# Mixture-of-experts stage: weights loaded at changes of expert, rows requested earlier, biases through TensorE, and a gather that adds

### What does this kernel compute?

```python
h = layernorm(x)                        # 1024 rows of 1024
logits = h @ W_gate + b_gate            # 8 experts
top2 = the two largest logits of a row
y[e] = relu(h @ W_e[e] + b_e[e])        # needed only for the rows that chose e
x = x + tanh(g_ffn[0]) * (y[first] + y[second]) / 2
```

### What was edited?

Weights and rows: the load of a unit has a condition, whether the slot's owner is another than that of the slot before; where it isn't, the raw weights in SBUF stay, and the split into high and low parts is made from them again. The rows of slot j + 1 are requested ahead of the weights of slot j. Biases: all eight are loaded once, split into high and low parts, and enter PSUM by two products with a one-hot column per slot; ScalarE makes the ReLU straight from PSUM, and VectorE's addition is gone. Clearing of the slots moves to the start of the program, as copies of x. Routing: logits are made with the gate's weights stationary and 512 rows moving, and turned back; counting products are in bf16; the statistics of x are taken in the stage before. End: eight gathers, then eight gathers that add in the DMA, and one addition to x for each tile.

```diff
+            for i in range(0, NS, NT):
+                n = min(NS - i, NT) * P
+                sp.dma_start(slots[i * P:i * P + n, :], a["x"].rearrange("b s d -> (b s) d")[0:n, :]).then_inc(s_clear, 16)
+            sp.wait_ge(s_clear, 16 * math.ceil(NS / NT))
...
+                    for t in range(TB):
+                        i = TB * b + t
+                        dve.wait_ge(s_xa, i + 1)
+                        dve.bn_stats(stats[:, i, 0:6], X[:, i, 0:512])
+                        dve.bn_stats(stats[:, i, 6:12], X[:, i, 512:1024]).then_inc(s_xst, 1)
...
-    norm_vector, norm_gpsimd = norm_steps(k, "e")
+    norm_vector, norm_gpsimd = norm_steps(k, "e", counted=True)
...
+    def logits(pe, b):
+        pe.wait_ge(s_cpa, TB * (b + 1))
+        pe.wait_ge(s_cpv, TB * (b + 1))
         for kc in range(KD):
-            ins = pe.matmul(bank[4][:, t * E:(t + 1) * E], HT0[t % 2][:, kc, :], wg[:, kc, :], start=kc == 0,
-                            stop=kc == KD - 1)
+            ins = pe.matmul(bank[4 + b][0:E, :], wg[:, kc, :], HT0[b][:, kc, :], start=kc == 0, stop=kc == KD - 1)
         ins.then_inc(s_lgp, 1)
...
-            sp.wait_ge(s_zero, 1)
-            sp.dma_start(Hs.rearrange("(n p) d -> p n d", p=P), bc(y[0][:], 1, NS)).then_inc(s_clear, 16)
+            sp.wait_ge(s_bz, 1)
+            for row in (0, 32):
+                sp.dma_start(be[row:row + E, :], a["be"]).then_inc(s_be, 16)
             sp.wait_ge(s_owner, 1)
 
-            def weights(j, e):
+            def weights(j, e, other):
                 for u in range(NU):
                     if j:
                         sp.wait_ge(s_wlo, NU * (j - 1) + u + 1)
-                    sp.dma_start(raw[:, 2 * u:2 * u + 2, :], a["we"][e, :, 2 * u:2 * u + 2, :]).then_inc(s_raw[u], 16)
-                    if j and u == 2:
-                        middle(j - 1)
+                    sp.dma_start(raw[:, 2 * u:2 * u + 2, :], a["we"][e, :, 2 * u:2 * u + 2, :], cond=other
+                                 ).then_inc(s_raw[u], 16)
+                    if j >= 3 and u == 2:
+                        store(j - 3)
...
-            experts_of = {}
             for j in range(NS):
                 e = sp.value_load(owneri[0:1, j:j + 1], min_val=0, max_val=E - 1)
-                experts_of[j] = e
-                if 1 <= j:
-                    slots(j - 1)
-                weights(j, e)
-            slots(NS - 1)
-            bias(NS - 1, experts_of[NS - 1])
+                if j == 1:
+                    sp.wait_ge(s_fill, 16 * 2 * NT)
+                    slots(0)
+                    slots(1)
+                if 1 <= j < NS - 1:
+                    slots(j + 1)
+                weights(j, e, sp.value_load(other_owner[0:1, j:j + 1], min_val=0, max_val=1) if j else None)
...
             for t in range(NT):
-                for i in range(2):
-                    pool.indirect_dma_start(out=got[t][i][:], out_offset=None, in_=Ys,
-                                            in_offset=bass.IndirectOffsetOnAxis(sloti[:, i, t:t + 1], 0)
-                                            ).then_inc(s_got[t], 16)
+                pool.indirect_dma_start(out=got[t][:], out_offset=None, in_=Ys,
+                                        in_offset=bass.IndirectOffsetOnAxis(sloti[:, 0, t:t + 1], 0)
+                                        ).then_inc(s_got[t], 16)
+            for t in range(NT):
+                pool.wait_ge(s_got[t], 16)
+                pool.indirect_dma_start(out=got[t][:], out_offset=None, in_=Ys,
+                                        in_offset=bass.IndirectOffsetOnAxis(sloti[:, 1, t:t + 1], 0),
+                                        compute_op=ALU.add).then_inc(s_got[t], 16)
...
             def relu(j):
-                act.wait_ge(s_sum, j + 1)
-                act.activation(y[j % 3][:], y[j % 3][:], ACT.Relu).then_inc(s_rel, 1)
+                act.wait_ge(s_used, NU * (j + 1))
+                if j >= 3:
+                    act.wait_ge(s_ys[j % 3], 16 * (j // 3))
+                o = k.psum[:, 2 * (j % 2):2 * (j % 2) + 2, :].rearrange("p b q -> p (b q)")
+                act.activation(y[j % 3][:], o, ACT.Relu).then_inc(s_rel, 1)
...
             for j in range(NS):
                 if j >= 2:
-                    pe.wait_ge(s_sum, j - 1)
+                    pe.wait_ge(s_rel, j - 1)
+                for i in range(2):
+                    pe.matmul(bank[2 * (j % 2) + i], onehot[:, j:j + 1].to_broadcast([64, P]), beh[:, 512 * i:512 * i + 512],
+                              start=True, stop=False)
...
-            def total(j):
-                if j >= 3:
-                    dve.wait_ge(s_ys[j % 3], 16 * (j // 3))
-                dve.wait_ge(s_be[j % 2], 16 * (j // 2 + 1))
-                dve.wait_ge(s_used, NU * (j + 1))
-                o = k.psum[:, 2 * (j % 2):2 * (j % 2) + 2, :].rearrange("p b q -> p (b q)")
-                dve.tensor_tensor(y[j % 3][:], o, be[j % 2][:], ALU.add).then_inc(s_sum, 1)
...
             for t in range(NT):
                 dve.wait_ge(s_got[t], 32)
-                for i in range(2):
-                    if i:
-                        dve.wait_ge(s_add, 2 * t + 1)
-                    dve.scalar_tensor_tensor(out=X[:, t], in0=got[t][i][:], scalar=half[:], in1=X[:, t],
-                                             op0=ALU.mult, op1=ALU.add).then_inc(s_add, 1)
-                dve.wait_ge(s_add, 2 * t + 2)
+                dve.scalar_tensor_tensor(out=X[:, t], in0=got[t][:], scalar=half[:], in1=X[:, t],
+                                         op0=ALU.mult, op1=ALU.add).then_inc(s_add, 1)
+                dve.wait_ge(s_add, t + 1)
```

More of the change, by code:

```diff
@@ L7 @@
+import math
 from contextlib import ExitStack
@@ L33 @@
 E = 8
+NS = (2 * NT * P - E) // P + E
 NH1, G1, HD1, T1 = 32, 8, 32, 1024
@@ L183, in build @@
         y2T = hT
+        slots = nc.dram_tensor("e_slots", (NS * P, D), F32).ap()
+        s_clear = sem("slots_cleared")
         s_x = [sem(f"x_loaded{b}") for b in range(B)]
@@ L200, in build @@
                              "outputs_copied outputs_turned sums_inverted att_done").split()]
-        s_gu, s_sil, s_y2, s_xa = [sem(n) for n in "gate_up silu_done y2_done x_added0".split()]
+        s_gu, s_sil, s_y2, s_xa, s_xst = [sem(n) for n in "gate_up silu_done y2_done x_added0 new_stats".split()]
         stage = ExitStack()
@@ L924, in write @@
                                                  op0=ALU.mult, op1=ALU.add).then_inc(s_xa, 1)
+                    for t in range(TB):
[3 more added lines that the diff above has]
+                        dve.bn_stats(stats[:, i, 6:12], X[:, i, 512:1024]).then_inc(s_xst, 1)
+                    for t in range(TB):
+                        i = TB * b + t
+                        dve.wait_ge(s_xst, i + 1)
+                        ins = dve.bn_aggr(meanvar[:, i], stats[:, i])
             def gate(b):
@@ L951, in build @@
         core.free, core.x_at, core.outv = keep.at, x_at, outv
+        core.slots = slots
         core.psum, core.bank = psum, bank
@@ L995, in experts @@
     nc, a, sem, bank, X = k.nc, k.a, k.sem, k.bank, k.X
-    NS = (2 * NT * P - E) // P + E
     RING = 5
@@ L1000, in experts @@
     MAGIC = 1.5 * 2.0 ** 23
-    Hs = nc.dram_tensor("e_slots", (NS * P, D), F32).ap()
+    Hs = k.slots
     Ys = nc.dram_tensor("e_results", (NS * P, D), F32).ap()
@@ L1011, in experts @@
     hs = [r.take(f"e_hs{j}", [P, D], F32) for j in range(3)]
-    be = [r.take(f"e_be{j}", [P, D], F32) for j in range(2)]
+    be = r.take("e_be", [64, D], F32)
+    beh = r.take("e_be_parts", [64, D], F32R)
+    pid = r.take("e_pid", [64, 1], F32)
+    pidi = r.take("e_pidi", [64, 1], I32)
+    onehot = r.take("e_onehot", [64, NS], F32R)
     y = [r.take(f"e_y{j}", [P, D], F32) for j in range(3)]
@@ L1021, in experts @@
     sel = r.take("sel", [P, NT, E], F32)
-    lower = r.take("lower", [P, P], F32)
-    ones = r.take("e_ones", [P, P], F32)
+    selb = r.take("sel_counted", [P, NT, E], BF16)
+    lower = r.take("lower", [P, P], BF16)
+    ones = r.take("e_ones", [P, P], BF16)
+    lgT = r.take("e_logitT", [E, B, S], F32)
     tiles = r.take("e_tiles", [P, E], F32)
@@ L1035, in experts @@
     owneri = r.take("e_owneri", [P, NS], I32)
+    other_owner = r.take("e_other_owner", [P, NS], I32)
     half = r.take("e_half", [P, 1], F32)
@@ L1041, in experts @@
     hrow += [rh2.take(f"e_h{t}", [P, D], F32) for t in range(4, NT)]
-    HTf = HTh
     rg = k.Region(wring_at)
[L1044 to L1049, removed]
+    got = [rg.take(f"e_got{t}", [P, D], F32) for t in range(NT)]
+    HT0 = [k.Region(wring_at + 2 * RING * D * 4 * b).take(f"e_HT{b}", [P, KD, S], F32) for b in range(B)]
+    s_wg, s_be, s_bz = sem("gate_loaded"), sem("expert_biases_loaded"), sem("expert_biases_cleared")
+    s_beh, s_bel = sem("expert_biases_hi"), sem("expert_biases_lo")
     s_raw = [sem(f"expert_block_loaded{c}") for c in range(NU)]
@@ L1053, in experts @@
     s_got = [sem(f"results_gathered{t}") for t in range(NT)]
```

(125 more changed lines are left out.)

4 lines of the change are left out of this document (removed).

### What did one profiled run look like?

The page is one execution under the profiler, slowest core; times in us unless marked ns, Lnnn a source line. Parts: engine busy times, 40 slices in busy tenths (PEclk is TensorE's granted clock), DMA queues, the critical chain, the costliest instruction groups (busy, mean ns, idle before and its releaser), DMA issues. The chain is left out here.

```text
span 3065.5 us, 36567 instructions
## 1 busy us (share of the span) xinstructions
PE 2386.2 (78%) x12960; PEld 1935.5 (63%) x12960; DVE 2151.0 (70%) x3508; ACT 1573.3 (51%) x3399; POOL 565.5 (18%) x367
## 2 busy tenths in 40 slices
PE   4976369764547777729999989999278898898898
PEld 4754257542536555617888878888156686686686
DVE  4464554545446656668999889997987878878876
ACT  3552244522035545517989879888343443343442
POOL 1012300023110000030000000000443334334331
PEclk8586765667568888858999989999579999999999
DMA  3000000000488878740000000000100000000002
GB/s 120 1 1 0 0 1 1 1 0 0 181 327 304 300 294 304 279 163 6 1 1 1 3 10 1 1 1 1 65 25 21 14 21 18 18 21 18 18 15 110
DMA packets 48345, 204.52 MB, mean 67 GB/s; under 512 B 6538, under 2 KB 8611, under 8 KB 36004
## 3 DMA queue, kind: packets, MB, share of 16 engines
q1 hardware_dynamic: 43556, 185.40, 16.4%
q0 software_dynamic: 4608, 16.78, 1.4%
HBM read 161.26 MB, written 40.89 MB: 66 GB/s over the span
## 5 line engine op out<-in xcount | busy, mean ns | idle before, releaser
L1683 DVE CUSTOM_DVE_ANT_0 a_probs<-psum,mask 128x1024 f32<-128x1024 f32 x256 | 310.4, 1214 | 52.9 <-PE psum L1572 52.9
L1692 DVE TENSOR_TENSOR a_PT_lo<-psum,a_PT_hi 128x512 fp32r<-128x512 f32 x512 | 328.5, 683 | 14.1 <-ACT a_PT_hi L1489 14.1
L1489 ACT ACTIVATE a_PT_hi<-psum 128x512 fp32r<-128x512 f32 x512 | 276.3, 592 | 70.2 <-PE psum L1584 69.5
L1479 ACT ACTIVATE a_probs<-a_probs,a_smin 128x1024 f32<-128x1024 f32 x256 | 294.7, 1151 | 12.9 <-DVE a_smin L1683 12.9
L1584 PE MATMUL psum<-ident,a_probs 128*128 128x128 f32 x2048 | 275.6, 277 | 11.0 <-DVE a_PT_lo L1692 10.7
L1601 PE MATMUL psum<-a_PT_hi,a_V 128*64 128x256 f32 x1024 | 277.5, 299 | 1.4 <-DVE a_PT_lo L1692 1.4
L1584 PEld LDWEIGHTS psum<-ident,a_probs 128*128 128x128 f32 x2048 | 234.0, 142 | 58.0 <-issue 24.8
L1343 DVE TENSOR_TENSOR We_lo<-We_raw,We_hi 128x2048 fp32r<-128x2048 f32 x92 | 210.7, 2292 | 81.5 <-ACT We_hi L1185 81.5
L1847 POOL TENSOR_TENSOR f_v<-f_v,f_round 128x1024 f32<-128x1024 f32 x64 | 154.2, 2410 | 468.9 <-DVE f_v L2043 468.9
L1601 PE MATMUL psum<-a_PT_lo,a_V 128*32 128x256 f32 x1024 | 235.7, 279 | 0.0
L1996 PE MATMUL psum<-f_W1T_hi,f_DT_hi 128*128 128x512 f32 x448 | 187.8, 419 | 50.6 <-DVE f_W1T_lo L2010 50.6
(11 more groups left out here) (282 smaller groups left out, 5551.8 us busy)
## 6 DMA issues: line engine op xcount, KB each, us to landing
We_raw<-in_we SPq DMA_DIRECT2D x92, 1024.0 KB, 7.7
f_raw<-in_w SPq DMA_DIRECT2D x56, 256.0 KB, 2.6
e_slots<-e_y SPq DMA_DIRECT2D x1, 11776.0 KB
e_hs<-e_slots SPq DMA_DIRECT2D x23, 512.0 KB, 7.1
e_be<-in_be SPq DMA_DIRECT2D x23, 512.0 KB, 6.6
e_results<-e_y SPq DMA_DIRECT2D x23, 512.0 KB, 7.5
X<-in_x SPq DMA_DIRECT2D x2, 2048.0 KB, 8.2
out_x<-X SPq DMA_DIRECT2D x1, 4096.0 KB, 11.7
```

Source lines behind the costliest of these rows:

```text
L1479: act.activation(Pb[:, w % NPB, :], Pb[:, w % NPB, :], ACT.Exp, scale=-1.0, bias=smin[:, n % 2, h:h + 1], accum_out=rsum[:, n % 2, h:h + 1 ...
L1489: act.activation(PTh[j][:, 4 * half:4 * half + 4, h % 2, :], bank[4 + half].rearrange("p (c q) -> p c q", q=P), ACT.Copy).then_inc(done, 1)
L1683: dve.tensor_tensor_reduce(Pb[:, w % NPB, :], sc, mask[:, n % TB], -1.0, 3e38, ALU.add, ALU.min, smin[:, n % 2, h:h + 1]).then_inc(s_m, 1)
L1692: dve.tensor_tensor(PTl[j][:, c, h % 2, :], bank[4 + half].rearrange("p (c q) -> p c q", q=P), PTh[j][:, c, h % 2, :].bitcast(F32), ALU.su ...
```

### How long did it take before?

| what | value |
|---|---|
| time, median of 3 (lowest to highest) | 3050.79 us (3044.4 to 3068.19) |
| the profiled execution: own time, span | 3067.26 us, 3065.5 us |
| mean granted TensorE clock | 0.831 |
| stretch 870 to 1290 us (slots 0 to 21): PE / VectorE / ScalarE busy | 304.16 / 254.43 / 213.36 of 420 us |
| the same stretch: granted clock, share of the DMA engines, rate | 0.85, 0.80, 300 GB/s |
| routing, first request to owners known | 771.5 to 836.6 us |
| of it: statistics of x, 16 operations of 0.68 us, on VectorE | 771.6 to 781.7 us |
| of it: products that count rows per expert | 826.2 to 833.2 us |
| scatter of the rows, first issue to first load of a slot | 836.0 to 869.7 us |
| gather of the results, one indirect DMA from issue to landing | 6.0 us |

### What did the forecast say?

Transfers were taken to bound the expert loop before, TensorE after. The loop's 142 us saved, less 26 at changes of expert, net 116, plus 10 beside it, gave 2925 us, range 2885 to 2970.

### Faster or slower?

New time over old: 0.9486, so faster.

| | before | changed |
|---|---|---|
| median of 4 | 3055.11 us | 2897.72 us (2887.39 to 2911.99) |
| ratio, 95% interval | | 0.9486 [0.9423, 0.9549] |
| profiled execution: own time, span | 3067.26, 3065.5 us | 2906.4, 2904.7 us |

What follows compares the result with a forecast made beforehand.

Steps and rivals of the forecast that it cites:

- the wait that goes away: Expert loop: with rows requested over a slot ahead, 6.3 us less in each of 22.5 slots, 142 us.
- Who waits in the loop: Expert stage: TensorE waits for the slot's rows, behind weights in one DMA queue; after the change TensorE bounds the loop.
- The rest is idle time: Expert loop: of 19.6 us a slot, TensorE needs 10.9 for products and 1.97 for transposes; the rest waits for rows.
- The stretch is bound by transfers: Expert loop before: a slot's 5.5 MB at 300 GB/s take about 18 us, so transfers were called the bound.
- 26 us back at the seven changes of expert: Expert loop: 5 MB at each change need 17 us at 300 GB/s, 3.7 us over the slot; 26 us lost.
- 13.3 us a slot: Expert loop after: TensorE needs 10.9 us for products, 2.0 for transposes and 0.45 for two bias products.
- The count of 22.5 slots: Expert loop: the number of slots by which the saving of 6.3 us each was multiplied, giving 142 us.
- Ten us beside the loop: Outside the loop: cheaper counting products, partly hidden statistics and half the end's additions, against later adding gathers; 10 us saved.
- The way to the other side: Adding gathers run serially, skipped loads still move bytes: loop gains some 20 us, end loses 60; 3090 us; slower: 0.03.

### Why was the prediction right, and which of its steps missed?

The prediction said 2925 us, 2885 to 2970; measured were 2897.72 us, from 3055.11 us before (ratio 0.9486, interval 0.9423 to 0.9549). The saving, 157 us, was forecast some 30 us too low, at 126 us; its main part, the wait that goes away, was right.

**The main cause.** In the expert loop TensorE waited for the rows of each slot, whose request stood behind weights in one DMA queue, and the next weights waited in turn for TensorE, through the ring of five buffers for the split weights. The change breaks this circle and leaves TensorE as the only limit: the loop, from the first to the last transposes, falls from 420.7 to 277.3 us, 143.4 of the 160.8 us between the two profiled executions, and a slot takes 12.67 us with TensorE busy throughout. Of the 143.4 us, 115.5 us are idle time of TensorE that went away, and 28 us its own work, done at a granted clock of 0.99 instead of 0.85. Taken off one after the other: the broadcast load of a bias per slot was worth 33 us (put back, unused, into a kernel that requests the rows late, behind the weights, and loads the weights for every slot, it took the loop from 385.4 to 418.5 us), the early request of the rows 89 us (385.4 to 296.0 us with weights still loaded for every slot), and the skipped weights the last 19 us (296.0 to 277.3 us); 2 us are left for VectorE's addition and other differences. The last two overlap: with late rows, skipping the weights is worth 60 us (385.4 to 325.7), and the early rows then 48 us (325.7 to 277.3).

**Who waits in the loop (right).** TensorE waits for the rows, behind weights; its own work sets the slot afterwards. The trace of the changed kernel shows no idle time before the transposes but at the first slot.

**"The rest is idle time" (right only in part).** The prediction set 12.9 us of work against a slot of 19.6 us and called all of the difference, some 144 us over 21.5 slots, TensorE's wait. It took the products at the spacing of a stretch at full clock. In the trace of before TensorE was idle for 115.5 us of the loop; the remainder was work at the lower clock, which the prediction had no term for. That it came back as well, since without the waits the granted clock rose from 0.85 to 0.99, was not argued, and in that the sum was lucky.

**"The stretch is bound by transfers" at 300 GB/s (missed).** The 300 GB/s were what the queue moved while it waited. With weights loaded for every slot and the rows early, the same queue moved 378 GB/s at a DMA share of 0.99, and a slot took 13.8 us; with the same bytes and late rows it moved 298 GB/s and took 17.9 us. The share of 0.80 in the loop before was the sign, as it read 0.99 where transfers did set the pace. The bytes were also put too low: four units of weights, rows, bias and results are 5.77 MB a slot, not 5.5, and the bias is 0.5 MB of them, not 1 MB; at 300 GB/s that is 19.2 us.

**26 us back at the seven changes of expert (missed; the largest error of the sum).** It followed from that rate: 17 us for 5 MB against a slot of 13.3 us. In the trace the slots follow at 12.67 us through the changes too. At the 13.8 us that a slot took with all weights loaded, seven changes would be some 7 x 1.1 = 8 us, an estimate from these two figures, and the changed kernel shows not even that: ScalarE waited 2.7 us for weights from 870 us on. Without this term the loop's forecast is 142 us; measured are 143.4 us.

**13.3 us a slot (a little high).** The transposes were taken at 1.97 us, as they are after a wait at the lower clock. Without the waits the granted clock is 0.99 and they take 1.03 us; the two bias products take 0.65 us, start to start, instead of 0.45. So the slot is 12.67 us. The count of 22.5 slots, where 21.5 lie between the first and the last transposes, evened that out: that 142 us came so close to 143.4 is in part luck.

**Ten us beside the loop (too low).** Between the two profiled executions it was 17 us, and 25 us without the stage before. The routing fell by 24.9 us, from 64.5 to 39.6: the statistics left it, the logits as wide matmuls took 14 us of TensorE instead of 25, and the counting products under 1 us instead of 7. The stage before was 7.9 us longer, and the statistics of the second half take 5.1 us there; but over the profiled kernels with this same code it ended anywhere from 760.7 to 780.1 us, against 771.5 us before, so what the statistics cost there is not shown. The adding gather gave nothing: with 16 plain gathers in its place the kernel took 2898.55 us, and the end 40.9 instead of 41.1 us, since the additions saved on VectorE were paid for by its first addition starting 17.6 us after the first gather instead of 6.8 us.

**The way to the other side (did not come).** Skipped loads moved no bytes (129.58 MB in all for 204.52 before), and the end lost nothing. Had the skip failed, the early rows would still have kept the loop at 296.0 us.

What stays open: the bias load's share is shown in this order only, and by a single execution; neither the early rows nor the skipped weights were tried in a kernel that still loads the biases. How much of the lower clock goes back to each wait was not measured apart.

### What carries over to other kernels?

A rate of a DMA queue that is read while its own requests wait is no ceiling; before transfers are called the bound, look for a DMA share near 1 (0.80 in the loop before, 0.99 where they did set the pace). In a queue that goes in program order, a small load that the critical engine needs next belongs ahead of the large loads that can wait, and it should be asked for a whole step earlier: here, with the bias load gone, this alone was worth 89 us, and 15 skipped loads of 4 MB alone 60 us. Idle time of TensorE costs more than its length where the granted clock falls with it (32.8 us of waits went with a loop 48.4 us longer): count the busy time of the stretch too, not only the waits. Work moved from an engine into a DMA (the adding gather) gains nothing if it makes the engine start later by as much.

### What did the runs show of the hardware?

A conditional load that is skipped is cheap: it still counts up its semaphore, the bytes of 15 skipped loads are missing in the total (129.58 MB, and 192.50 MB with the same loads made: 62.9 MB), and slots with and without a load take the same 12.67 us.

In the kernel that loads the weights for every slot, one queue of 1 MB and 0.5 MB transfers kept up 378 GB/s over 296 us, at a DMA share of 0.99. The Trainium skill (DMA: Bandwidth & Descriptors, Specifications) puts the fabric's ceiling at 435 GB/s and the HBM limit of a core at about 358 GB/s; this run, on one core, lies between the two, so here the second did not bind.

A wait goes with more than its length. With the rows requested late the eight waits of the loop add up to 32.8 us, but the loop is 48.4 us longer: after these waits, of 1.9 to 7.5 us, the transposes take 1.09 to 1.97 us instead of 1.03, and the loop's granted clock is 0.93 instead of 0.99, that is, some of it ran at the lower of the two levels, 1.2 instead of 2.4 GHz.

The clock also scatters where nothing was changed: from 100 to 200 us, in the mixer, the granted clock was 0.55 in the profiled execution of the changed kernel and 0.74 in that with weights loaded for every slot (windows; the column before the last two), and the first half of the mixer ended 16 us later in the former.

```profile
100.00:200.00 100.00, 99.78 (x487) 77.04 (x487) 47.84 (x139) 50.03 (x144) 0.00 (x0) 0.55 0.00 1
```

```profile
100.00:200.00 100.00, 97.72 (x610) 74.62 (x611) 55.39 (x158) 59.70 (x166) 0.00 (x0) 0.74 0.00 1
```
